# Frequency filter on 16 images: row-group FP32 products in the output stream, and no projection ahead of the pause

**Trace summary.** One profiled execution on the slowest core, in us unless ns is written; L12 is line 12 of the kernel. 1 busy time (PEld: TensorE's weight loads), 2 busy tenths in 40 slices (PEclk: granted clock), 3 DMA queues, 4 the chain that ended last, 5 costly groups with the idle time before them and its releaser, 6 DMA issues.

```text
span 1631.6 us, 40162 instructions
## 1 busy us (share of the span) xinstructions
PE 1466.3 (90%) x17172; PEld 1086.3 (67%) x17360; DVE 1058.1 (65%) x1890; ACT 660.5 (40%) x1473; POOL 75.3 (5%) x116
## 2 busy tenths in 40 slices
PE   5799897999989999898999989899899998989977
PEld 1476775767767666676767767676676766767665
DVE  7377574766756666575765766567576675757667
ACT  1334343443534434343443534344244343534433
POOL 0000000000000000000000000000000000000000
PEclk9999999999999999999999999999999999999999
DMA  9649799697997979899697997969979797997938
GB/s 343 250 152 385 310 366 358 256 394 304 382 384 290 396 263 385 333 352 396 252 381 283 390 392 269 389 261 410 356 288 393 285 378 314 378 383 260 397 138 353
DMA packets 140832, 540.52 MB, mean 331 GB/s; under 512 B 8944, under 2 KB 9456, under 8 KB 140656
## 3 DMA queue, kind: packets, MB, share of 16 engines
q1 hardware_dynamic: 140656, 537.95, 85.9%
HBM read 269.48 MB, written 268.44 MB: 330 GB/s over the span
## 4 chain that ended last, share of the span: by engine, by line
PE 53%; DMA 30%; DVE 10%; ACT 3%; issue 2%; SPq 1%; DVEq 0%
DMA out<-x_slots 18%; PE ps L427 14%; DMA x_slots<-in_x 12%; PE ps L381 10%; PE ps L441 9%; PE ps L415 6%; PE ps L532 4%; PE ps L398 3%; PE ps L483 3%; PE ps L392 2%; DVE x_slots L735 2%; DVE spectrum L873 1%; PE ps L492 1%; ACT room L614 1%; DVE spectrum L774 1%
## 5 line engine op out<-in xcount | busy, mean ns | idle before, releaser
L735 DVE TENSOR_TENSOR x_slots<-ps,x_slots 128x1024 f32<-128x1024 f32 x512 | 617.9, 1220 | 165.1 <-PE ps L441 155.8
L427 PEld LDWEIGHTS ps<-room,pick 128*128 128x128 fp8e4 x6144 | 384.2, 98 | 114.2
L427 PE MATMUL ps<-room,pick 128*128 128x128 bf16 x6144 | 423.8, 219 | 0.0
L585 ACT CAST room<-ps 128x512 bf16<-128x512 f32 x512 | 299.6, 585 | 306.5 <-PE ps L427 305.2
L381 PE MATMUL ps<-x_slots,w_in_sb 128*32 128x256 f32 x4096 | 289.6, 402 | 68.7 <-DMA x_slots<-in_x 50.2
L441 PE MATMUL ps<-room,w_terms 128*128 128x512 bf16 x836 | 264.9, 380 | 21.2 <-issue 10.4
L561 ACT COPY projected<-ps 128x256 f32<-128x256 f32 x256 | 95.3, 372 | 303.4 <-PE ps L381 303.4
L381 PEld LDWEIGHTS ps<-x_slots,w_in_sb 128*32 128x32 f32 x4096 | 111.1, 112 | 159.5 <-DMA x_slots<-in_x 65.3
L398 PE MATMUL ps<-w_terms 128*128 128x256 bf16 x1440 | 193.9, 275 | 0.0
L398 PEld LDWEIGHTS ps<-w_terms 128*128 128x128 bf16 x1440 | 137.0, 99 | 31.9 <-issue 12.8
L415 PE MATMUL ps<-mats_sb,spectrum 128*128 128x128 f32 x1024 | 143.5, 282 | 14.1 <-DVE spectrum L873 10.6
(11 more groups left out here) (77 smaller groups left out, 973.3 us busy)
## 6 DMA issues: line engine op xcount, KB each, us to landing
x_slots<-in_x SPq DMA_DIRECT2D x256, 1024.0 KB, 8.7
out<-x_slots SPq DMA_DIRECT2D x256, 1024.0 KB, 10.0
mats_sb<-in_mats SPq DMA_DIRECT2D x1, 609.5 KB, 4.3
x_slots<-in_w_out_t SPq DMA_DIRECT2D x8, 16.0 KB, 5.5
x_slots<-in_bin_numbers SPq DMA_DIRECT2D x1, 90.0 KB, 3.3
theta_sb<-in_theta SPq DMA_DIRECT2D x1, 65.0 KB, 3.9
x_slots<-in_bins SPq DMA_DIRECT2D x1, 65.0 KB, 3.6
swing_sb<-in_swing SPq DMA_DIRECT2D x1, 32.5 KB, 3.2
```

The source lines that it names most:

```text
L427: mm = nc.tensor.matmul(terms[u % 2][:, W * r:W * r + W], pick[:, part, stands, :], y_parts[pair % 2][:, part, W * i:W * i + W], start=(pa ...
L585: nc.scalar.copy(stack[u % 2], terms[u % 2]).then_inc(stacked, 1)
L735: nc.vector.tensor_tensor(rows, expanded[u % 2], rows, ALU.add).then_inc(added, 1)
```

**Timings so far.**

| what | value |
|---|---|
| profiled execution, its own time | 1633.37 us |
| its span | 1631.6 us |
| granted TensorE clock, mean | 0.983 |
| TensorE (PE) busy | 1466.3 us, 90% |
| VectorE (DVE) busy | 1058.1 us, 65% |
| ScalarE (ACT) busy | 660.5 us, 40% |
| GpSimd (POOL) busy | 75.3 us, 5% |
| data DMA queue, share of 16 engines | 85.9% |
| bytes read and written | 269.48 MB and 268.44 MB |
| chain that ended last | PE 53%, DMA 30%, DVE 10%, ACT 3% |

**Reference program.**

```python
x_proj = jnp.einsum('mc,bchw->bmhw', w_in, x)                 # 256 -> 16 modes
fs = jnp.fft.fftshift(jnp.fft.fft2(x_proj, norm='ortho'), axes=(-2, -1))
energy = jax.vmap(lambda w: jax.ops.segment_sum(w, bin_idx, num_segments=N_BINS))(weighted)
...                                                           # smooth, peaks, top_k(2), region
gain = gain * (1.0 - other_high) + other_high * BETA
fs_enh = fs * gain[:, None, :, :]
x_enh = jnp.fft.ifft2(jnp.fft.ifftshift(fs_enh, axes=(-2, -1)), norm='ortho').real
out = jnp.einsum('cm,bmhw->bchw', w_out, x_enh)               # 16 -> 256
return x + out
```

**Change tried.** The expansion takes FP32 rows and weights as they are. The filtered rows are made for four tiles at a time (`filter_rows`, four blocks an image), copied once by ScalarE (`copy_rows`), and lie so that every pair of image rows of the 16 modes fills one group of 32 partitions. `w_out_sb` holds the weights in both halves of each group, with zeros in the other half. A product reads one group of 32 rows (`tile_position`), all 128 columns. The splits, `pick_terms`, the copies of the stack and GpSimd's part are gone, and so are their tables and their setup. An addition now takes one half of the channels of one tile (same 128x1024 elements), and three buffers in PSUM take turns instead of two. `AHEAD` and `LEAD` are 0: nothing is projected in the pause, which holds 60 dummies, and tile t of the next image is projected in step t.

```diff
-AHEAD = 2
-LEAD = 1
+WARM_PAIRS = 6
+AHEAD = 0
+LEAD = 0
+ORDER = [(0, 0), (0, 1), (1, 0), (1, 1)] + [
+    (t + i, k) for t in range(2, TILES, 2) for k in range(NK) for i in range(2)]
...
-            def pick_terms(b, u):
...
-                        mm = nc.tensor.matmul(terms[u % 2][:, W * r:W * r + W], pick[:, part, stands, :],
-                                              y_parts[pair % 2][:, part, W * i:W * i + W],
...
+            def expand(b, n):
+                t, k = ORDER[n]
+                block = t // BLOCK_TILES
+                pe.wait_ge(y_copied, b.at(BLOCKS, block + 1))
+                if n >= 3:
+                    pe.wait_ge(added, b.at(PAIRS, n - 2))
+                if n < WARM_PAIRS:
+                    keep_warm(4, 2 * (n % 3))
+                for i in range(2):
+                    chunk = 2 * (t % BLOCK_TILES) + i
+                    stands = 2 * BANDS - 1 - chunk if block >= BLOCKS // 2 else chunk
+                    g, e = stands % BANDS, stands // BANDS
+                    rows = slice(BAND * g, BAND * g + BAND)
+                    mm = nc.tensor.matmul(expanded[n % 3][:, i, :], w_out_sb[rows, e, P * k:P * k + P],
+                                          y_sb[block % 2][rows, :], start=True, stop=True,
+                                          tile_position=(BAND * g, 0), skip_group_check=True)
+                mm.then_inc(ex_ready, 1)
...
             def stream(old, new):
                 if old:
-                    keep_warm(10, 7)
+                    keep_warm(10, 5)
                     filter_rows(old, 0)
-                    keep_warm(10, 7)
-                    filter_rows(old, 1)
-                    pe.wait_ge(y_split, old.at(PAIRS, 1))
-                    keep_warm(1, 7)
-                    pick_terms(old, 0)
+                    keep_warm(4, 5)
...
+                for s in range(TILES + lead + 1 if new else TILES):
+                    if new and ahead <= s - lead - 1 < TILES:
+                        turn_tile(new, s - lead - 1)
+                    if old and s < TILES:
+                        expand(old, 2 * s)
+                        expand(old, 2 * s + 1)
+                        if s in BLOCK_AT:
+                            filter_rows(old, BLOCK_AT[s])
+                    if new and ahead <= s - lead < TILES:
+                        if s - lead in WARM_BEFORE:
+                            keep_warm(WARM_BEFORE[s - lead])
+                        project(new, s - lead)
...
             def step(b):
                 if b.number > 0:
-                    for t in range(AHEAD):
-                        project(b, t)
-                        keep_warm(4)
-                        turn_tile(b, t)
-                        keep_warm(6)
-                    keep_warm(12)
+                    keep_warm(60)
                     back(b.before())
...
+            def copy_rows(b, block):
+                act.wait_ge(y_ready, b.at(BLOCKS, block + 1))
+                if block >= 2:
+                    act.wait_ge(ex_ready, b.at(PAIRS, 2 * BLOCK_TILES * (block - 1)))
+                nc.scalar.copy(y_sb[block % 2].rearrange("p (i n) -> p i n", i=CHUNK), yp).then_inc(y_copied, 1)
...
+                def add(n):
+                    dve.wait_ge(ex_ready, old.at(PAIRS, n + 1))
+                    t, k = ORDER[n]
+                    rows = xs[:, old.slot(t), k, :].rearrange("p (i n) -> p i n", i=2)
+                    nc.vector.tensor_tensor(rows, expanded[n % 3], rows, ALU.add).then_inc(added, 1)
```

More of the change, by code:

```diff
@@ L34 @@
 WARM_BEFORE = {13: 8, 14: 12, 15: 4}
-AHEAD = 2
-LEAD = 1
[L37 to L45, removed]
+WARM_PAIRS = 6
+AHEAD = 0
+LEAD = 0
+PAIRS = 2 * TILES
+BLOCKS = 4
+BLOCK_TILES = TILES // BLOCKS
+BROWS = H // BLOCKS
+CHUNK = 4
+BLOCK_AT = {2: 1, 6: 2, 10: 3}
+ORDER = [(0, 0), (0, 1), (1, 0), (1, 1)] + [
+    (t + i, k) for t in range(2, TILES, 2) for k in range(NK) for i in range(2)]
+DONE = [max(n for n, (tile, _) in enumerate(ORDER) if tile == t) + 1 for t in range(TILES)]
 HIGH_RATIO, ALPHA, BETA = 0.3, 1.2, 0.8
@@ L83, in spectrum_tables @@
     return to_columns(theta), to_columns(bins.astype(f)), swing
[L86 to L92, removed]
 def column_tiers():
@@ L104, in column_tiers, with row_order @@
     return tiers
+def row_order():
+    h = np.arange(H // 2).reshape(BLOCKS // 2, 2, BANDS, CHUNK)
+    return h.transpose(0, 3, 2, 1).reshape(-1)
 def transform_tables():
@@ L130, in transform_tables @@
         "fold_im": np.concatenate([fold_cos, -fold_sin]),
-        "back_h": np.concatenate([fold_cos.T, fold_sin.T], axis=1),
+        "back_h": np.concatenate([fold_cos.T[:, row_order()], fold_sin.T[:, row_order()]], axis=1),
         "back_w": np.concatenate([re_rows, im_rows]),
@@ L144, in transform_tables, with spectral_filter @@
     return np.concatenate(list(tables.values()), axis=1).astype(np.float32), places
-def spectral_filter(nc, x, w_in_t, w_out_t, mats, theta, bins, bin_numbers, swing, places, out):
+def spectral_filter(nc, x, w_in_t, w_out_t, mats, theta, bins, bin_numbers, swing, out):
     tiers = column_tiers()
@@ L164, in spectral_filter @@
         w_in_sb = sb("w_in_sb", [P, NK, BAND])
-        w_terms = sb("w_terms", [P, C], BF16)
-        pick = sb("pick", [P, PARTS, ROWS, len(TERMS) * M], FP8)
+        w_out_sb = sb("w_out_sb", [P, 2, C])
         theta_sb = sb("theta_sb", [P, 2, HW_])
@@ L183, in spectral_filter @@
         numbers_sb = free_slots[:, tables_at + 256:tables_at + 256 + NBINS]
[L184 to L187, removed]
         swing_sb = sb("swing_sb", [P, HW_])
@@ L203, in spectral_filter @@
         room = sb("room", [P, 7 * GW])
[L204 to L207, removed]
+        y_sb = [room[:, 512 * s:512 * s + 512] for s in range(2)]
         parts = sb("magnitude_parts", [P, PARTS * HW_ + BAND - PARTS], BF16)
@@ L219, in spectral_filter @@
         by_mode = turned.rearrange("p (h m) -> p m h", m=M)
+        turned_rows = turned.rearrange("p (d b i n) -> p d b i n", d=2, b=BLOCKS // 2, i=CHUNK)
         squares = [room[:, g * 2 * GW:(g + 1) * 2 * GW].rearrange("p (c n) -> p c n", c=2) for g in range(2)]
@@ L237, in spectral_filter @@
         ps = ctx.enter_context(nc.psum_tensor("ps", [P, 8, 512], F32))
[L241 to L245, removed]
+        expanded = [ps[:, 2 * n:2 * n + 2, :] for n in range(3)]
+        pj = ps[:, 6, 0:2 * W]
+        tr = ps[:, 6, 2 * W:4 * W].rearrange("p (r n) -> p r n", r=2)
+        yp = ps[:, 7, :].rearrange("p (i n) -> p i n", i=CHUNK)
         half = [ps[:, 2 * g:2 * g + 2, 0:GW] for g in range(GROUPS)]
@@ L264, in spectral_filter @@
         y_ready = sem("y_ready")
[L265 to L270, removed]
+        y_copied = sem("y_copied")
         ex_ready = sem("expanded_ready")
@@ L289, in spectral_filter @@
         vec = sem("vector_step")
-        N_TABLES = 7 + len(TERMS)
+        N_TABLES = 6 + 2 * BANDS
         class Batch:
@@ L321, in _ @@
         def _(sp):
-            sp.wait_ge(cleared, 1)
+            sp.wait_ge(cleared, 2)
             sp.dma_start(w_in_sb[:, :, 0:M], w_in_t.rearrange("(k p) m -> p k m", k=NK)).then_inc(tables_in, 16)
@@ L333, in store @@
             def store(b, t):
-                sp.wait_ge(added, b.at(UNITS, 2 * t + 2))
+                sp.wait_ge(added, b.at(PAIRS, DONE[t]))
                 slot = b.slot(t)
@@ L349, in step @@
                     if b.number == 0 and t == 0:
-                        for term in range(len(TERMS)):
-                            sp.dma_start(w_out_8[M * term:M * term + M, :], w_out_t).then_inc(tables_in, 16)
-                        sp.dma_start(places_sb, places).then_inc(tables_in, 16)
+                        for n in range(2 * BANDS):
+                            sp.dma_start(w_out_sb[M * n:M * n + M, n % 2, :], w_out_t).then_inc(tables_in, 16)
                         sp.dma_start(theta_sb[:], theta).then_inc(tables_in, 16)
@@ L370, in _ @@
         def _(pe):
+            idle = matrix["ident"].bitcast(BF16)
             def project(b, t):
@@ L393, in turn_tile, with keep_warm, filter_rows @@
                 mm.then_inc(transposed, 1)
-            def keep_warm(products, bank=6):
+            def keep_warm(products, bank=7):
                 for _ in range(products):
-                    nc.tensor.matmul(ps[:, bank, 0:C], w_terms[:, 0:P], w_terms[:], start=True, stop=True,
+                    nc.tensor.matmul(ps[:, bank, 0:C], idle[:, 0:P], idle, start=True, stop=True,
                                      skip_group_check=True)
-            def filter_rows(b, pair):
-                if pair == 0:
+            def filter_rows(b, block):
+                if block == 0:
@@ L404, in filter_rows @@
                     pe.wait_ge(v_copied, b.at(GROUPS, GROUPS))
                 else:
[L407 to L411, removed]
+                    pe.wait_ge(y_copied, b.at(BLOCKS, block))
+                late = block >= BLOCKS // 2
+                half_block = BLOCKS - 1 - block if late else block
```

(125 more changed lines are left out.)

**Effect.** Slower: a run takes 8.7% more time than it did.

The changed kernel takes 1763.2 us (median of 4 runs, 1752.26 to 1770.86) against 1621.74 us for the kernel before. The ratio is 1.0867, 95% interval 1.0791 to 1.0943. 141 us over 15 images (the first has no old image beside it) are some 9 us an image.

The account below looks back on a forecast made before the run. It took the DMA queue's stream and the pause, with all slots held, to bound each image in turns. Some 1.5 us in each of 15 images and 5 at the end, 28 us off, gave 1592 us, range 1555 to 1650.

Parts of the forecast that it names:

- The start of the stream changes little.: From filter products to first store: products, copy, expansion and two additions take about 7 us, against 7.7 before.
- Projection ahead: In the pause: the way back no longer waits for it in perhaps half the images; some 1.5 us an image.
- The products by row groups: In the stream: if row groups overlap in pairs, a tile's four FP32 products take 2.2 us, the tile near 4.
- The way to slower that the prediction named as the strongest: In the stream: no overlap, 4.4 us of products a tile, TensorE-bound, near 2050 us; slower overall had chance 0.25.
- The clock: In the lighter stream: a falling clock would give some 1660 us; slower overall had chance 0.25.
- The last image: At the end, with stores alone: goes from TensorE's pace to VectorE's, about 5 us less.

**Why the prediction was wrong.**

The prediction said 1592 us, faster; the kernel takes 1763.2.

**The main cause.** The change puts too much between the first additions of each image, so that the DMA queue starves just when it could start again. All 22 slots are held during the pause, and loads follow only on stores. The third store came 6.1 us after the first before and 15.0 us after it now; the DMA engines were 60% busy in the first 15 us after the first store, against 92% before, and the image's last load went out 61.1 instead of 51.9 us after the first store. Of these 9.2 us, 7.4 are there by load 9 of the image's 16; the rest is a slower queue behind it. The first store itself came 0.4 us sooner and the pause was 0.8 us shorter, so an image is 8.1 us longer. In 15 images that is 122 of the 123 us between the two profiled executions (the medians are 141 us apart). With all that stood between the first additions taken away (projection three steps later, no dummies, the filter block a step later, tiles 0 to 3 one by one) and the row-group products kept, the kernel took 1651.14 us: 112 of the lost 147 us came back (the kernel before took 1616.35 us beside it). Projection three steps later alone gave 66 of them, and completing each tile before the next one alone 31; the dummies and the filter block were not tried by themselves.

**"The start of the stream changes little."** This is the step that failed. It summed the way from the filter to the first store, about 7 us against 7.7, and that sum held: 7.3 us against 7.7. But the queue lives on the stores behind the first as well, and the prediction put the steps to the second and third at nothing, without a reason: the third store alone came 8.9 us later. The terms could be read off: from the trace of the kernel before, 1.07 us for a projection at full clock and 1.16 us for four filter products, so about 2.3 us for a block of eight; from the diff, four dummies before each of the first six pairs, projection in steps 0 and 1 that had been in the pause, and an order in which tile 2 is complete only in step 3.

**Projection ahead.** It was read only as a wait to be dropped, some 1.5 us an image. The pause did shorten, but by half of that, from 22.2 to 21.4 us in the mean. But projection ahead and one step late is also what keeps the first three steps free. In the kernel before, with its old products, taking it away (tile t then projected in step t) cost 74 us.

**The products by row groups.** They overlap, and better than predicted. Expected were 2.2 us for the four of a tile. Where two tiles take turns, so that four products in a row read four distinct groups of 32 rows, four took 1.14 us, and tile by tile 1.92 us. The way to slower that the prediction named as the strongest, no overlap and a stream bound by TensorE near 2050 us, did not come. The Trainium skill, "TensorE: Matmul & The Clock Gate", under "Part 3: Packing small matmuls", says that products in different row groups run at once; the trace agrees, by 1.14 us for four in distinct groups against 1.92 us where pairs repeat their groups. That TensorE then had time to spare in the steady stream (a step of 3.0 us against 4.0) bought nothing, because there the DMA queue sets the pace, at more than 5 us a tile.

**The clock.** The prediction priced a clock that falls in the lighter stream at some 1660 us. It did fall: to a mean of 0.56 in one stretch of 10 us, around a wait of 3.6 us for a load, and four products took 2.09 us there. But it was 1.00 from the first store to load 9 in all 15 images, and that is where 7.4 of the 9.2 us were lost. The kernel with projection ahead put back ran at a mean of 0.929, lower than the change's 0.942, and was 62 us faster; the one with additions tile by tile ran at 0.995 and still took 1732 us. The clock is not the main cause. What it cost behind load 9 was not isolated.

**The last image.** It was to save about 5 us, by going at VectorE's pace. From the last way back to the end it took 64.1 us before and 65.3 us after, so nothing was saved.

**What to carry to other kernels.**

Where buffers are all held through a pause, the time lost depends on how fast they are freed after it, and not on the first one alone: write out the issue times of the first three or four stores, with all that stands between them, before judging a new order. Work that only fills time (the next image's projections, dummies, a block made for four tiles at once) belongs behind those stores; moving the projections there took 66 us off by one number. Dummies left out had a price as well: the granted clock fell to a mean of 0.71 between the first stores, and in the last image, where no load paces the work, some 5 us were lost. An order that lets products of two tiles run side by side completes the first of them late, so use it only behind the first stores.

**What the runs showed that was not expected.**

The two halves of the change cost about the same and nearly add up. Nothing projected ahead, on the old products, cost 74 us; the new products with their order and dummies, and the projection ahead put back, cost 84 us over the kernel before; together they cost 147.

The steady part of the queue also got slower. Between loads 9 and 14, one load and one store (2 MB) took 5.17 us before, 5.42 in the change, 5.51 with nothing between the first additions, 5.69 with additions tile by tile, and 5.45 in the kernel before without projection ahead. The time that the data packets took in all (the share of 16 engines times the span) rose from 1401.5 to 1454.6 us, for the same 537.9 MB. As it also shows without the row-group products (1423.1 us), they can't be the only reason. Nor can the clock: between these loads it was 1.00 in all 15 images of the kernel with nothing between the first additions, and of the one with additions tile by tile. No run isolated it: it stays open, and with it what the stream of the best new kernel has over the old one, 1.0 us an image.
